# Later row units, the first Gram chunks between the last tables, and eleven looked-up tables instead of twelve, in a recommendation tower

## The edit

In the list of steps, each `rows` unit of tile 0 and tile 1 stands one to three tables later, and the first two Gram chunks of tile 0 stand between the last tables. Table 12 is no longer looked up but gathered for tile 3 too; table 9 is looked up from tile 1 on instead of tile 2. The number of gathers stays 65: 19, 16, 15 and 15 for the four tiles instead of 19, 17, 15 and 14. In stretches of at most four units between Gram chunks two accumulation banks take turns instead of four. The loads of the layer weights are issued after the last looked-up table instead of after the seventh, and VectorE adds the two dense weight blocks before `turn 0` instead of in `make 7`.

```diff
--- before.py
+++ after.py
@@ -22,7 +22,7 @@
 H1, H2 = 512, 256
 
 
-HOT_FROM = [(0, 0), (3, 0), (7, 0), (8, 0), (13, 0), (17, 0), (19, 0), (2, 1), (5, 1), (9, 2), (10, 2), (12, 3)]
+HOT_FROM = [(0, 0), (3, 0), (7, 0), (8, 0), (13, 0), (17, 0), (19, 0), (2, 1), (5, 1), (9, 1), (10, 2)]
 ONEHOT = [f for f, _ in HOT_FROM]
 FIRST = [t for _, t in HOT_FROM]
 FROM = [t * P for t in FIRST]
@@ -90,13 +90,14 @@
 def schedule():
 
     text = """
-        make 0, make 1, make 2, hot 0, make 3, hot 1, rows 0 0, make 4, hot 2, rows 0 1, make 5, hot 3, rows 0 2,
-        make 6, hot 4, rows 0 3, make 7, hot 5, make 8, hot 6, rows 0 4, make 9, hot 7, make 10, hot 8,
-        gram 0 0, gram 0 1, make 11, hot 9, gram 0 2, gram 0 3, turn 0, hot 10, hot 11, rows 1 0, rows 1 1, rows 1 2,
-        dense 0, pairs 0, rows 1 3, rows 1 4, l1 0, gram 1 0, gram 1 1, gram 1 2, gram 1 3, turn 1, l2 0, rows 2 0,
-        l3 0, rows 2 1, dense 1, pairs 1, rows 2 2, rows 2 3, l1 1, gram 2 0, gram 2 1, gram 2 2, gram 2 3, turn 2,
-        l2 1, rows 3 0, l3 1, rows 3 1, dense 2, pairs 2, rows 3 2, rows 3 3, l1 2, gram 3 0, gram 3 1, gram 3 2,
-        gram 3 3, turn 3, l2 2, l3 2, dense 3, pairs 3, l1 3, l2 3, l3 3
+        make 0, make 1, make 2, hot 0, make 3, hot 1, make 4, hot 2, rows 0 0, make 5, hot 3, make 6, hot 4, rows 0 1,
+        make 7, hot 5, make 8, hot 6, rows 0 2, make 9, hot 7, rows 0 3, make 10, hot 8, rows 0 4, hot 9, gram 0 0,
+        hot 10, gram 0 1, rows 1 0, gram 0 2, rows 1 1, rows 1 2, gram 0 3, rows 1 3, turn 0, gram 1 0, gram 1 1, pairs 0,
+        dense 0, l1 0, gram 1 2, gram 1 3, turn 1, l2 0, rows 2 0, l3 0, rows 2 1, dense 1, pairs 1, rows 2 2, rows 2 3,
+        l1 1,
+        gram 2 0, gram 2 1, gram 2 2, gram 2 3, turn 2, l2 1, rows 3 0, l3 1, rows 3 1, dense 2,
+        pairs 2, rows 3 2, rows 3 3, l1 2, gram 3 0, gram 3 1, gram 3 2, gram 3 3, turn 3, l2 2, l3 2, dense 3,
+        pairs 3, l1 3, l2 3, l3 3
     """
     steps = []
     for step in text.split(","):
@@ -111,10 +112,13 @@
 
 
 def banks():
-    at, run = [], 0
+
+    at, run, last = [], 0, 1
     for kind, _, _ in STEPS + [("gram", TILES, 0)]:
         if kind == "gram":
-            at += [(n - run + 2) % X_RING for n in range(run)]
+            ring = X_RING if run > X_RING else 2
+            at += [(n - run + 2) % X_RING if ring == X_RING else (last + 1 + n) % 2 for n in range(run)]
+            last = at[-1] if at else last
             run = 0
         elif kind in ("hot", "rows", "pairs"):
             run += 1
@@ -285,7 +289,7 @@
                 if j == 2:
                     sp.dma_start(ident_s[:], consts[:, 0:P]).then_inc(ident_in, 16)
                     sp.dma_start(dense[:], dense_t).then_inc(dense_in, 16)
-                if j == FULL - 1:
+                if j == NHOT - 1:
                     sp.dma_start(wd[:], w_dense).then_inc(wd_in, 16)
                     sp.dma_start(wd2[:], w_dense2).then_inc(wd_in, 16)
                     sp.dma_start(wp[0:KP, :, :], w_pairs.rearrange("(k p) n -> p k n", p=KP)).then_inc(wp_in, 16)
@@ -554,9 +558,6 @@
                     dve.wait_ge(dense_in, 16)
                     dve.tensor_copy(x_t[:, :, 0].rearrange("d (t i q) -> d t i q", t=TILES, q=QUAD),
                                     dense[:].rearrange("d (t q i) -> d t i q", t=TILES, q=QUAD)).then_inc(dense_set, 1)
-                if j == 7:
-                    dve.wait_ge(wd_in, 32)
-                    dve.tensor_tensor(wd[:], wd[:], wd2[:], ALU.add).then_inc(wd_summed, 1)
 
             def copy_gram(t, c):
                 if t >= 2 and c == 0:
@@ -570,6 +571,10 @@
                 for q in range(QUAD - BY_VECTOR_IN[n], QUAD):
                     to, grams = gram_places(n, q)
                     dve.tensor_copy(to, grams).then_inc(gram_copied[True], 1)
+
+            def sum_dense_weights():
+                dve.wait_ge(wd_in, 32)
+                dve.tensor_tensor(wd[:], wd[:], wd2[:], ALU.add).then_inc(wd_summed, 1)
 
             def turn_gram(t):
                 n = CHUNKS * (t + 1)
@@ -633,6 +638,8 @@
                 elif kind == "gram":
                     copy_gram(a, u)
                 elif kind == "turn":
+                    if a == 0:
+                        sum_dense_weights()
                     turn_gram(a)
                 elif kind == "pairs":
                     copy_z(a)
```

## What the kernel has to compute

```python
e = jnp.stack([tbl_0[ids[:, 0]], ..., tbl_25[ids[:, 25]]], axis=1)      # (512, 26, 128)
combined = jnp.concatenate([dense_output[:, None, :], embeddings], axis=1)
interactions = jnp.einsum('bfd,bgd->bfg', combined, combined)
interactions_flat = interactions[:, iu, ju]                             # 351 pairs
z = jnp.concatenate([dense_output, interactions_flat], axis=1)
h = jnp.concatenate([z, r_dense_output], axis=1)                        # W_top1 is 607 x 512
h = jnp.maximum(h @ W_top1 + b_top1, 0.0)
h = jnp.maximum(h @ W_top2 + b_top2, 0.0)                               # 512 x 256
y = h @ W_top3                                                          # 256 x 1
```

## Baseline

| what | value |
|---|---|
| time, median of 3 runs (lowest, highest) | 127.88 us (126.83, 130.14) |
| the profiled execution: its time, its span | 126.42 us, 124.6 us |
| TensorE busy | 110.1 us (88%) |
| VectorE, ScalarE, GpSimd busy | 75.0, 67.5, 73.0 us |
| GpSimd, 65 indirect DMAs | 72.8 us busy, 0.30 us between two of them |
| an indirect DMA from issue to landing | 2.4 us least, 3.5 us median, 9.7 us most |
| VectorE busy in 10:20, 20:30, 30:40, 40:50, 50:60 us | 10.0, 9.3, 4.7, 9.0, 8.9 us |
| granted TensorE clock in 10:20, 20:30, 30:40, 40:50 us | 1.00, 0.84, 0.84, 0.98 |
| weights of the layers issued | 22.2 to 26.4 us |
| TensorE, the last looked-up table (12) | 64.4 to 67.0 us |
| TensorE, the Gram chunks of tile 1 | 73.22 to 80.08 us |

### Its profile

One profiled execution on the slowest core, in us unless ns is written; L12 is line 12 of the kernel. 1 busy time (PEld: TensorE's weight loads), 2 busy tenths in 40 slices (PEclk: granted clock), 3 DMA queues, 4 the chain that ended last, 5 costly groups with the idle time before them and its releaser, 6 DMA issues.

```text
span 124.6 us, 2115 instructions
## 1 busy us (share of the span) xinstructions
PE 110.1 (88%) x764; PEld 97.1 (78%) x764; DVE 75.0 (60%) x187; ACT 67.5 (54%) x124; POOL 73.0 (59%) x69
## 2 busy tenths in 40 slices
PE   6939999769249999999999999989999999997773
PEld 2238888457037889999999899979999799996761
DVE  5899999997506989988599302385024840246100
ACT  7196989995317588768853216531165322652031
POOL 1887989888877877888788777777774000000000
PEclk9999999976995999999999999999999999999999
DMA  3889998999999696651112121212111000000000
GB/s 65 271 279 358 355 332 217 227 251 233 328 355 331 190 248 189 223 168 43 42 42 58 47 59 51 54 51 59 51 54 51 0 5 0 3 5 0 0 0 1
DMA packets 9117, 16.50 MB, mean 132 GB/s; under 512 B 2272, under 2 KB 4258, under 8 KB 9107
## 3 DMA queue, kind: packets, MB, share of 16 engines
q1 hardware_dynamic: 7027, 12.11, 32.2%
q0 software_dynamic: 2080, 4.26, 12.6%
HBM read 16.36 MB, written 0.00 MB: 131 GB/s over the span
## 4 chain that ended last, share of the span: by engine, by line
PE 66%; POOL 18%; DMA 7%; issue 5%; ACT 2%; DVE 1%; ACTq 0%
PE ps_g L372 22%; POOL rows L308 18%; PE ps_l L401 9%; PE ps_x L341 6%; PE ps_x L343 6%; PE ps_l L414 5%; DMA rows<-in_tbl,idx 5%; PE ps_g L341 4%; PE ps_g L343 3%; PE ps_l L390 3%; PE ps_x L354 2%; PE ps_l L421 2%; ACT h L504 2%; PE ps_g L354 2%; DMA idx<-in_gather_ids 1%
## 5 line engine op out<-in xcount | busy, mean ns | idle before, releaser
L308 POOL DMA_INDIRECT rows<-in_tbl,idx x65 | 72.8, 1120 | 21.9 <-issue 19.5
L539 DVE TENSOR_SCALAR hot<-ids_b,numbers 128x512 fp32r<-128x512 int32 (+3 forms) x94 | 35.4, 439 | 10.0 <-PE ps_x L343 7.1
L372 PE MATMUL ps_g<-x_t 128*123 128x104 f32 x256 | 28.3, 270 | 0.0
L372 PEld LDWEIGHTS ps_g<-x_t 128*123 128x123 f32 x256 | 28.0, 188 | 0.0
L489 ACT ACTIVATE prod<-ps_g 32x208 f32<-32x208 f32 (+1 forms) x49 | 16.4, 334 | 11.7 <-PE ps_g L372 10.8
L341 PE MATMUL ps_x<-hot,hi 128*128 128x512 f32 (+2 forms) x55 | 20.6, 381 | 2.1 <-DVE lo L530 2.1
L572 DVE COPY prod<-ps_g 27x208 f32<-27x208 f32 (+1 forms) x15 | 5.7, 379 | 24.6 <-PE ps_g L372 24.5
L343 PE MATMUL ps_x<-hot,lo 128*128 128x512 f32 (+2 forms) x55 | 20.1, 373 | 0.0
L480 ACT ACTIVATE x_t<-ps_x 128x512 f32<-128x512 f32 (+3 forms) x15 | 11.9, 790 | 13.0 <-PE ps_x L354 9.7
L530 DVE TENSOR_TENSOR lo<-raw,hi 128x1024 fp32r<-128x1024 f32 (+2 forms) x13 | 16.1, 1240 | 0.1
L457 ACT ACTIVATE hi<-raw 128x1024 fp32r<-128x1024 f32 (+2 forms) x13 | 14.0, 1077 | 3.6 <-DMA raw<-in_tbl 3.0
(11 more groups left out here) (48 smaller groups left out, 101.8 us busy)
## 6 DMA issues: line engine op xcount, KB each, us to landing
ids_b<-in_hot_ids SPq DMA_DIRECT2D x12, 256.0 KB, 5.4
raw<-in_tbl SPq DMA_DIRECT2D x5, 576.0 KB, 10.6
raw<-in_tbl SPq DMA_DIRECT2D x6, 448.0 KB, 5.9
rows<-in_tbl,idx POOLq DMA_INDIRECT x65, 3.5
wp<-in_w_pairs SPq DMA_DIRECT2D x1, 702.0 KB
wd<-in_w_dense SPq DMA_DIRECT2D x2, 256.0 KB, 6.2
w2s<-in_w SPq DMA_DIRECT2D x1, 512.0 KB, 9.7
raw<-in_tbl SPq DMA_DIRECT2D x7, 52.0 KB
```

The lines of the kernel that those rows point to most:

```text
L308: pool.indirect_dma_start(rows[:, t % ROWS_RING, g - HOT_IN[0], :], None, tables[ORDER[g]], bass.IndirectOffsetOnAxis(idx[:, t, g:g + 1], ...
L372: last = pe.matmul(ps_g[n % 2][0:GROWS, i, 0:QUAD * GCOLS], x[:, c * CHUNK + i, :, :].rearrange("d q s -> d (q s)")[:, 0:GROWS], x[:, c * ...
L539: dve.tensor_scalar(hot[:, n % HOT_RING, FROM[j]:], ids_b[:, j % IDS_RING, FROM[j]:], row_number[DEPTH[j]][:, k:k + 1], None, ALU.is_equal ...
```

## Timing with the edit

The edit cost 6.4% of the run time.

| what | before | after |
|---|---|---|
| median (lowest, highest), side by side | 129.01 us (126.83, 130.96) | 136.62 us (135.12, 137.69) |
| profiled execution: time, span | 126.42, 124.6 us | 137.69, 135.9 us |
| TensorE, VectorE, GpSimd busy | 110.1, 75.0, 73.0 us | 112.3, 71.4, 86.7 us |
| mean granted TensorE clock | 0.973 | 0.937 |

The ratio is 1.064, with a 95% interval of 1.042 to 1.086: slower by about 6%, against a forecast of 1.6% faster. The ratio compares only the executions within 1.5% of each kernel's fastest; but the executions of these kernels differ by more than a measurement's noise, mostly with a lower mean granted clock in the longer ones, and as that spread turned out to be part of the subject, medians and ranges here are of all executions.

What follows compares the result with a forecast made beforehand. GpSimd's gather pace bounds the kernel: 97.2 + 0.35 + 23.5 = 121.0, plus 1 to 1.8 us for a lowered clock, gives 122.5 against 124.6; from the median 125.8 us, 1.6% faster, range 122.8 to 128.4.

Steps and rivals of the forecast that it cites:

- the last gather would still be issued at about 94.2 us: GpSimd: the number of gathers stays 65, so the last is still issued at about 94.2 us, its rows there near 97.2.
- TensorE's two waits of 1.94 and 4.20 us: TensorE waiting for gathered rows of tile 0: later row units remove both, 9 us with the slower matmuls after them.
- the last one-hot: VectorE, setting the pace at 3.9 to 4.5 us a table, ends its one-hots near 52 instead of 66 us.
- the last chunk: End of the Gram of tile 1 on TensorE: near 70 instead of 80 us.
- the gathers end the kernel: End of the kernel: GpSimd's pace decides, so little of the earlier gain reaches the end.
- only 3 us of the gain are free: TensorE reached the last row units at 100.45 us; rows land near 97.2, so only 3 of the 10 us are free.
- 3 of landing, 0.35, 23.5: After the last gather's issue: landing 2.4 to 3.5 us, then 0.35, then 23.5 us from layer 1 to the end.
- a lowered clock: TensorE behind the new wait near the end: 1 to 1.8 us more.
- the new wait of 3.04 us: TensorE at the last rows of tile 3: a new wait of about 4 us.
- The other new wait: TensorE at the last rows of tile 2: a new wait of about 3 us.
- The way to a slower end: Table phase without pause: gathers stay about 2 us each to 50 us, last issued 6 us later, 131 us; slower chance 0.11.

## Review

### Why the prediction was wrong

**The step that failed: that the last gather would still be issued at about 94.2 us.** The forecast took GpSimd's pace from the kernel before, because the number of gathers stayed 65. In the changed kernel's trace the last was issued at 107.9 us, 13.7 us later, and the span grew by 11.3 us; even in its fastest execution, of 125.8 us, the last was issued at 97.7 us. The gathers stood still while VectorE made one-hots: three in a row took 4.0, 4.3 and 12.2 us where they had taken 1.3, 2.0 and 1.7.

**The main cause.** VectorE's one-hot instructions of 0.39 us, run back to back, lock GpSimd's gathers out, and the change took away the early pause that had ended such a run. Before, TensorE waited for gathered rows at 24 and at 32 us. VectorE's one-hots go into a ring of eight buffers that TensorE empties; it found the ring full, paused between 28.6 and 37 us, and the gathers got through. With the row units later and no weight loads ahead of the eighth table, nothing stopped VectorE from 10.1 to 38.3 us.

That one-hots of the fast form lock the gathers out is shown by two runs, and a third excludes the DMA traffic as the cause. With every one-hot in a form of 0.67 us that also writes a sum, VectorE had no pause from 18 to 39 us either, but no gather took over 2.02 us. With two such one-hots for each table, in the changed order, 5 us more work on VectorE, the kernel took 123.36 us (123.1 to 123.9). That is 13 us under the changed kernel's 136.62, 9 us under the 132.79 it had on the same chip that time (2.5 us under its fastest execution there), and 3.7% under the kernel before there (ratio 0.953 to 0.973). With four fifths of the table bytes from the fourth table on left out the gathers were locked out all the same, up to 8.8 us, at 136.68 us.

That the missing pause matters is shown by counting the executions with all one-hots in the fast form, on more than one chip. Where the traces show a pause of VectorE that begins by 35 us (the kernel before, the row units of tile 0 put back, the weight loads put back), all 36 executions took 122.4 to 131.5 us. Where they show none so early (the changed kernel, also with fewer table bytes, and with a wait of VectorE for gathered rows that found them landed), 9 of 13 executions took 134.1 to 138.0 us and four 124.8 to 128.8. So an early pause is no condition for a short time, but with one no execution was over 131.5 us. Nor is it the whole loss in the trace of 137.69 us: the 12th gather was issued there at 26.90 instead of 20.21 us, 6.7 us late, before VectorE had paused in either kernel. That part is the fall of the gathers between the one-hots. The gather of 12.22 us, which met no pause before 38.3 us, added 10.5 us, and 3.5 us were made up afterwards.

The Trainium skill, page "SBUF — State Buffer", section "Who interferes with whom", says that `tensor_scalar` and copies on VectorE can enter a mode that takes the port pair shared with GpSimd, and not in the form that also writes out its accumulator; the box on "The 'DVE blocks DMA' trap" on the same page says that descriptors of a DMA issued from GpSimd then cannot be written. This case's traces agree: with the form that writes its accumulator no gather took over 2.02 us, and the gather of 12.22 us ended 0.82 us after VectorE stopped. The ports and the descriptors themselves no run here shows. The lock-out was not over with one instruction: 25 instructions of VectorE began during the gather of 12.22 us. The Trainium skill, page "DMA: Bandwidth & Descriptors", section "SWDGE vs HWDGE vs iDMA", says that loads issued from the sync engine never touch the path that VectorE locks; here table loads issued at 27.6 to 36.1 us did flow while that gather stood, 3.04 of the 3.13 MB that were moved from 26 to 39 us, at 241 GB/s.

**Two parts of the change made the pause go away.** With the row units of tile 0 put back, all else as changed, the kernel took 122.4 to 127.3 us beside 129.4 to 131.5 before. With the weight loads put back ahead of the eighth table, it took 126.7 to 130.9 us in four executions and 127.2 in one on another chip; VectorE then waited 4 to 6 us for that table from 34.7 us on, and the slowest execution was 7 us under the changed kernel's slowest on that chip. The stall that looked like pure loss was also what kept the gathers going: late rows stop TensorE, TensorE stops VectorE, and that lets the late rows come.

**TensorE's two waits of 1.94 and 4.20 us were to go away, 9 us in all with the clock behind them.** They did not: they came back as 4.66 and 5.17 us, behind the gathers that were locked out. In an execution of the changed kernel with little lock-out (125.8 us) both were gone, the last one-hot ended at 51.9 us where 52 was forecast, but TensorE waited 2.62 us for the last rows of tile 1, and the first two chunks of its Gram then took 5.83 us at a granted clock of 0.61 (64.7 to 70.5 us), where they took 3.66 at 1.00 in the trace of 137.69 us; the last chunk was over at 78 us where 70 was forecast.

**That the gathers end the kernel, so that only 3 us of the gain are free.** Right, and it is why the loss is so large: with the last gather at 97.7, 98.9, 102.5 and 107.9 us in four executions of the changed kernel and of that with the weights put back, the span was 124.0, 125.3, 128.9 and 135.9 us, 26.3 to 28.0 us behind it. The forecast had 28.3 us: 3 of landing, 0.35, 23.5, and about 1.5 for a lowered clock. The last of these was seen: layer 1 behind the new wait of 3.04 us, forecast at 4, took 4.06 instead of 2.94 us, at a granted clock of 0.69 instead of 1.00. The other new wait, 3 us at the last rows of tile 2, is in neither of the changed kernel's traces.

**The way to a slower end was named and given too little.** It had gathers slow "with no pause in the table phase", 131 us, at a chance of 0.11. That was the mechanism; it took 2 us for each gather, near the 1.3 to 2.3 us of before, where most of the gathers held up in the traces took 3.6 to 4.3 us, about VectorE's period of 3.9 us for a table, and once 12. What the trace of before did show was a gather of 2.29 us, begun at 24.1 us, under a VectorE that was busy throughout, and 0.94 us when it was idle from 33 to 37 us; that was read as a rate, but it is a lock, whose cost went to 12.22 us for one gather.

**What stays open.** Eight executions of the changed kernel took 125.8 to 138.0 us, and there is one trace for each of two of them. The traces of all kernels hold 22 gathers of over 3 us: 17 ended 0.20 to 0.26 us after the subtraction behind a table's one-hots began, 3 ended 0.11 to 0.13 us after VectorE stopped, and the two longest, 12.22 and 8.79 us, passed two subtractions and one and ended 0.82 us after it stopped. So a gather that is locked out is mostly let go at the end of a table's run of fast instructions. But the gathers in the kernel before got through in 1.3 to 2.3 us between 12 and 28 us, at the same rhythm of VectorE; which gather gets through and which is held was not settled. It looks like a matter of phase. That the kernel before owes its smaller spread to its early pause fits the count above, but no run added such a pause to the changed order and nothing else: the one that was to do so met rows that had already landed. And the one-hots of 0.67 us differ from those of 0.39 us in form and in duration; which of the two frees the gathers was not tested apart.

### What to carry to other kernels

Gathers issued from GpSimd beside a VectorE full of fast one-input instructions can be held until VectorE pauses or does something else, so look where its pauses are before you remove a stall: what stalls one engine may be what feeds another. Where the gathers end the kernel, put a window for them into VectorE's longest run on purpose; here two slower one-hots for each table cost 5 us of VectorE, brought the median down by 9 to 13 us, and made the time steady to 0.8 us. Where one program's executions differ by 12 us, look for an instruction whose duration varies, in the list in order of time and not by its mean.

### What the runs showed of the hardware

- The same gather instruction took 0.94 us beside an idle VectorE and up to 12.22 us beside fast one-hots of 0.39 us run back to back; it ended 0.8 us after VectorE stopped (39.12 against 38.30 us, and 44.1 against 43.3 us). Of the 22 gathers of over 3 us, 17 ended 0.20 to 0.26 us after a two-input subtraction had followed the one-hots.
- VectorE's one-hot with a running sum took 0.67 instead of 0.39 us for 512 columns and let most gathers through at 0.94 to 0.95 us with VectorE busy throughout.
- The subtraction with two inputs held a gather too, but only for its own length: a gather begun at 17.32 us, in a subtraction from 17.03 to 18.2 us, took 1.75 us. The Trainium skill, page "SBUF — State Buffer", section "Who interferes with whom", has two-input instructions contend with GpSimd instructions that read SBUF; these 0.8 us fit that, as the gather reads its row numbers from SBUF. Two more gathers begun 0.3 us into a subtraction took 1.74 and 1.75 us.
- With no fast instruction in the way the gathers' own pace was 1.25 us each, 0.94 and 0.30 between two.
